# TTT preparation: rotary partner rows fetched by transfers inside SBUF in place of a product with a pair permutation

## The chip, the cores and the metric

The program runs on one core of a Trainium2 chip. Its engines are TensorE (PE in the profile, with its weight loads as PEld), VectorE (DVE), ScalarE (ACT), GpSimd (POOL) and SyncE (SP), which here only issues transfers (DMAs). The metric is device time in microseconds (us) of one execution of the whole program.

## The reference

The program is a small language-model tower over a batch of 4 sequences of 512 tokens with 192 channels: an embedding, attention, a routed feed-forward layer, a test-time-training (TTT) attention layer and a soft mixture of experts. The change lies in the preparation of the TTT layer. There each of 12 heads has 64 channels, and this part of the reference is computed:

```python
h = _layernorm(h)
xqk = x @ wq
XQ = causal_dwconv(xqk, conv_q_w, conv_q_b).reshape(Bx, Sx, H, D)   # 4 taps along the tokens
XK = causal_dwconv(xqk, conv_k_w, conv_k_b).reshape(Bx, Sx, H, D)
XV = (x @ wv).reshape(Bx, Sx, H, D)

def rope(x, cos, sin):
    xr = x.reshape(*x.shape[:-1], D // 2, 2)
    x1, x2 = (xr[..., 0], xr[..., 1])
    return stack([x1 * c - x2 * s, x1 * s + x2 * c], axis=-1).reshape(x.shape)

XQ, XK = rope(XQ, cos, sin), rope(XK, cos, sin)
ttt_lr = sigmoid(einsum('bsd,hd->bhs', x, lr_w) + lr_b[None, :, None])
# the recurrence uses XQ, XK, the target v - k = XV - XK, and the rates
```

The rotary step needs, for each channel, the channel it is paired with (0 with 1, 2 with 3, and so on): its partner.

## The kernel before, in words

`ttt_prepare` keeps channels on the 128 partitions and tokens along the row. One unit of work is one sequence and one pair of heads: 128 channels by 512 tokens of float32. There are 24 units, n = 0 to 23: unit n belongs to sequence n // 6 and head pair n % 6. Each unit has a key half (w = 1) and a query half (w = 0). The orders on all engines are written out by hand as loops over n. The steps of a unit are:

- TensorE projects the unit (`project`, L1083) into one PSUM bank, `X`.
- ScalarE writes the first tap of the convolution of both halves into the buffer `y` (`cy` in the trace; `first_tap`, L1220 for its first four columns and L1221 for the rest). `y` has two slots, so unit n + 1 overwrites what unit n - 1 left.
- VectorE adds the other three taps (`tap`, L1156), six instructions for both halves.
- GpSimd multiplies `y` with the cosines into `r1` (`rope_c`, L1295).
- TensorE multiplies `y` with a 128 by 128 matrix `pair` that swaps neighbouring channels (L1136), into the banks `ROT`.
- VectorE multiplies `ROT` with the signed sines into `r2` (`rope_s`; `partner`, L1163).
- GpSimd adds both into `kT_all` or `qT_all` (`rotated`, L1284).
- TensorE computes the target rows from the layer input and the finished keys (`target`, L1096 to L1098) and transposes the keys into rows (`turn_keys`, L1105). Once per sequence it computes the learning rates (`rates`, L1116).
- ScalarE copies the keys into `krows` (`keys_into_rows`, L1232) and the targets into `rows_` (`into_rows`, L1245).
- SP stores the key rows to memory, two transfers of 256 KB per unit (L1063), and once per sequence the target rows, eight transfers of 196 KB (L1069).

TensorE's loop step n is: projection of unit n + 1, targets and key transposes of unit n - 2, permutation of unit n. VectorE's is: taps of unit n, with the partner products of unit n - 1 in between. ScalarE's is: first taps of unit n + 1, then the rows of unit n - 2. SP waits for the key rows of one unit after the other. Each engine counts its finished steps in one semaphore (`Steps`), and the others wait for a count. The whole preparation is one block; the recurrence, the next stage, begins when all engines and the stores of this block are done.

## Time and profile before

| | |
|---|---|
| device time, median of 3 runs | 1489.01 us (1481.67 to 1489.25) |
| span of the profiled execution, first to last instruction | 1484.4 us |
| time of that execution outside its span | not given by the page |
| TensorE busy over the span | 1329.7 us (90%) |
| VectorE, ScalarE, GpSimd busy | 924.6, 738.7, 372.4 us |
| the stage of the change | from about 385 to 584 us |
| TensorE in the stretch 400 to 568 us | 160.25 of 168.00 us, granted clock 0.95 |

The profile is of one execution. Busy time is the time in which an engine had an instruction under way. A wait is idle time of an engine, put down to what ended it. The granted clock is the share of TensorE's full clock of 2.4 GHz. SPq is the queue from which SP issues transfers: the length of a row there is the time of the issue, and the landing is counted from the issue. Lengths of neighbouring instructions on one engine overlap a little, so the pace of a row of them is read from their starts.

### The profile page before, as it was taken

To read this page: it belongs to the slowest core of one execution; us is meant where nothing else is said; L and a number is where in the kernel's file an instruction comes from. 1 tells how busy PE (TensorE), PEld (TensorE's weight loads), DVE (VectorE), ACT (ScalarE), POOL (GpSimd) and SP (SyncE) were. 2 spreads that over 40 slices of the span, in tenths; PEclk is the share of its full clock that TensorE was granted. 3 is DMA by queue.
4 is the path that set the end of the run, shared out by engine and by line. 5 is a ranking of instruction groups with operands and counts; after the bars stand their busy time and mean duration, and the time that the engine had idled before them with its cause. 6 is when DMAs were issued, how large, how long until landed. Compare 5 with 4: busy or idle time off the path is not lost. (4 is left out here: it accounts for less than half of the span.)

```text
span 1484.4 us, 27693 instructions
## 1 busy us (share of the span) xinstructions
PE 1329.7 (90%) x10115; PEld 913.7 (62%) x10115; DVE 924.6 (62%) x2251; ACT 738.7 (50%) x1539; POOL 372.4 (25%) x424
## 2 busy tenths in 40 slices
PE   4899999798889998899999988898878887889988
PEld 3433333456357776677777767776643443889988
DVE  6578885413577775898888878878757765000001
ACT  1436656131234442788888847676542332434433
POOL 6400000000167775556665600000003223000000
PEclk8989999789889999999999999999879999999999
DMA  3432210000413334434434522121040000599931
GB/s 91 125 88 65 65 49 18 24 1 1 112 45 120 124 123 150 129 92 134 128 100 132 141 58 65 38 61 37 1 139 22 1 0 1 139 253 271 296 94 43
DMA packets 113234, 132.62 MB, mean 89 GB/s; under 512 B 27613, under 2 KB 98892, under 8 KB 113020
## 3 DMA queue, kind: packets, MB, share of 16 engines
q1 hardware_dynamic: 111580, 129.48, 30.9%
q0 software_dynamic: 1536, 1.59, 0.4%
q8 instruction: 72, 1.18, 0.3%
q14 instruction: 46, 0.38, 0.1%
HBM read 91.42 MB, written 37.88 MB: 87 GB/s over the span
## 5 line engine op out<-in xcount | busy, mean ns | idle before, releaser
L2297 POOL TENSOR_TENSOR m_cw<-m_E,m_f 128x1024 f32<-128x1024 f32 x16 | 45.1, 2817 | 358.2 <-DVE m_f L2242 358.2
L637 DVE TENSOR_REDUCE mx<-bank 128x1 f32<-128x512 f32 x192 | 119.5, 681 | 17.4 <-PE bank L559 17.1
L697 ACT ACTIVATE PT<-bank 128x1024 f32<-128x1024 f32 x96 | 94.2, 1022 | 67.9 <-PE bank L575 67.2
L1729 POOL TENSOR_SCALAR r_grD<-gr 32x192 f32<-32x192 f32 x192 | 101.5, 529 | 99.8 <-DVE gr L1623 52.9
L2382 DVE TENSOR_TENSOR x_eo<-bank,b 128x192 f32<-128x192 f32 x32 | 11.4, 358 | 162.7 <-PE bank L2359 162.7
L2348 PE MATMUL bank<-slT,w 96*128 x768 | 93.8, 281 | 7.6 <-DMA b<-in_m_b 3.9
L2370 ACT ACTIVATE x_g<-bank,w 128x128 f32<-128x128 f32 x192 | 53.0, 375 | 95.0 <-PE bank L2348 95.0
L1460 PE MATMUL bank<-r_grD,ek 128*128 128x256 f32 x384 | 100.0, 396 | 0.0
L2348 PEld LDWEIGHTS bank<-slT,w 96*128 96x128 f32 x768 | 91.2, 196 | 10.7 <-issue 10.7
L1460 PEld LDWEIGHTS bank<-r_grD,ek 128*128 128x128 f32 x384 | 67.7, 189 | 9.3
L559 PE MATMUL bank<-K,Q 97*128 97x512 bf16 x192 | 68.0, 405 | 5.4 <-DVE mx L637 3.9
L1673 ACT ACTIVATE r_t<-r_xh,r_cd 128x64 f32<-128x64 f32 x192 | 70.1, 427 | 0.6
L1451 PEld LDWEIGHTS bank<-gr,r_A 128*128 128x128 f32 x384 | 48.3, 193 | 34.3 <-DVE gr L1623 31.7
L2359 PE MATMUL bank<-w,x_g 128*128 128x192 f32 x384 | 67.6, 330 | 0.0
L1295 POOL TENSOR_TENSOR rope_c<-cy,rope 128x512 f32<-128x512 f32 x48 | 59.9, 1269 | 28.3 <-DVE cy L1156 28.3
L2150 PE MATMUL bank<-m_phi,m_xT 96*128 96x512 f32 x128 | 65.6, 643 | 0.8 <-ACT m_xT L2262 0.8
L1451 PE MATMUL bank<-gr,r_A 128*128 128x64 f32 x384 | 57.0, 285 | 9.5 <-DVE gr L1623 5.3
L2359 PEld LDWEIGHTS bank<-w,x_g 128*128 128x128 f32 x384 | 62.5, 192 | 0.7
L2272 ACT ACTIVATE cT<-bank 128x512 f32<-128x512 f32 x32 | 19.1, 597 | 88.1 <-PE bank L2157 88.1
L2166 PE MATMUL bank<-m_dw,m_xs 128*96 128x512 f32 x128 | 59.5, 606 | 0.0
L1702 POOL TENSOR_SCALAR KTz<-kT_all 64x384 f32<-64x384 f32 x68 | 56.9, 837 | 7.9 <-POOL r_grD L1729 5.0
L1136 PE MATMUL bank<-cy,pair 128*128 128x512 f32 x96 | 49.4, 640 | 10.3 <-DVE cy L1156 10.3
(359 smaller groups left out, 3154.0 us busy)
## 6 DMA issues: line engine op xcount, KB each, us to landing
w<-in_m_w SPq DMA_DIRECT2D x32, 579.0 KB, 6.6
w<-in_m_w SPq DMA_DIRECT2D x32, 576.0 KB, 6.1
k_d<-p_krows SPq DMA_DIRECT2D x48, 256.0 KB, 2.8
ek<-k_d SPq DMA_DIRECT2D x32, 384.0 KB
tgt<-c_d SPq DMA_DIRECT2D x33, 196.0 KB
c_d<-p_rows SPq DMA_DIRECT2D x32, 196.0 KB, 2.9
g_d<-gr SPq DMA_DIRECT2D x32, 192.0 KB
o_G<-g_d SPq DMA_DIRECT2D x32, 192.0 KB, 3.0
```

What stands on the lines that cost most here:

```text
L559: t_.matmul(bank, Q[r][0:RA, hd, qt * P:(qt + 1) * P], K[r][0:RA, hd, :], start=True, stop=True)\
L637: v.tensor_reduce(mx[u % 2][:, j // 4, j % 4:j % 4 + 1], slot(f"A{u}.{j}"), AX.X, ALU.max).then_inc(*dve.did(f"max{u}.{j}"))
L697: a.activation(PT[kt % 2][:, 2 * hp:2 * hp + 2, :], STB[s % 2][:, :, :], ACT.Exp, scale=DH ** -0.5)\
L1295: g.tensor_tensor(r1[:, n % 2, w, :], y[:, n % 2, w, :], rope[:, 0, :], ALU.mult).then_inc(*pool.did(f"m{w}.{n}"))
L1451: last = t_.matmul(Z[g][:, i * E1:(i + 1) * E1], A[g][:, i, :], gr[r][:, p * E1:(p + 1) * E1], start=False, stop=True, skip_group_check=True)
L1460: last = t_.matmul(SP_[g][:, i * B * E1:(i + 1) * B * E1], ek[r][:, p, :], grD[g][:, i, :, :].rearrange("p b e -> p (b e)"), start=False, ...
L1673: a.activation(t1[g][:, c], xh[g][:, c], ACT.Identity, bias=cd[g][:, 0, i:i + 1], scale=cd[g][:, 1, i:i + 1])\
L1729: last = g_.tensor_scalar(grD[g][rr, :, b, :], b3(gr[j % RING][rr, cols(g)]), 0.0, None, ALU.bypass)
L2150: last = t_.matmul(lbank(i, hf), xT[i // TB % 2][:, kc, (i % TB) * P:(i % TB + 1) * P], phi[:, kc, sl(hf)], start=(kc == 0), stop=(kc == 1))
L2166: last = t_.matmul(SB_[2 * kc + hf][0:DC, :], xs_of(n)[:, kc * DC:(kc + 1) * DC], dw[n % 2][:, sl(hf)], start=(t == 0), stop=(t == TB - 1) ...
L2348: last = t_.matmul(ps[2 * (i % 2) + c // 3][:, (c % 3) * P:(c % 3 + 1) * P], w1[i][:, kc, c * P:(c + 1) * P], slT[:, kc, bass.ds(q * XE + ...
L2359: last = t_.matmul(bank, gT[r % 2][:, c, :], w2[r][:, c * D:(c + 1) * D], start=(c == 0), stop=(c == HC - 1))
```

## The change

The matrix `pair` goes, and with it its load, its product on TensorE and the banks `ROT`. In its place SP copies the rows of `y` inside SBUF into a new buffer `yp` (`p_yp` in the trace): for each half one transfer moves the odd rows to the even places and one the even rows to the odd places, 64 partitions by 512 float32 each, so four transfers of 128 KB per unit (`swap`). VectorE's partner product reads and writes `yp` in place. The partner products and the sums of a unit move one loop step later (unit n - 2 in step n), and so do targets, key transposes and rows (unit n - 3 in step n, `LAG`). ScalarE's first taps of unit n + 1 wait for the copies of unit n - 1, since these read the slot of `y` that is overwritten. SP's loop step n is now: key stores of unit n - 3 (and with the sixth of a sequence its target stores), then the copies of unit n.

```diff
-        y, r1, r2 = (sb(n, [P, 2, 2, N]) for n in ("cy", "rope_c", "rope_s"))
+        y, r1, yp = (sb(n, [P, 2, 2, N]) for n in ("cy", "rope_c", "p_yp"))
         rows_ = sb("p_rows", [P, TB, 2, CL])
         krows, t15 = [sb(f"p_krows{r}", [P, TB, 2, P]) for r in range(2)], M["r_t15"]
         W0, B0, g2, mean0, blk = M["r_WB"][:, 0, :], M["r_WB"][:, 1, :], M["r_g2"], sb("p_mean0", [P, 2, HP]), M["blk"]
-        ident, pair, ps, kT_all, qT_all = M["ident"], M["pair"], M["ps"], M["kT_all"], M["qT_all"]
-        X, ROT, T, KT, LR = ps[0:2], ps[2:4], ps[4:6], ps[6], ps[7]
+        ident, ps, kT_all, qT_all = M["ident"], M["ps"], M["kT_all"], M["qT_all"]
+        X, T, KT, LR = ps[0:2], ps[4:6], ps[6], ps[7]
+        swapped = [[sem(f"p_swapped{w}{r}") for r in range(2)] for w in range(2)]
+        LAG = 3
...
-        dve = Steps(sem("p_dve"), [s for n in range(B * HP + 1) for s in
-                                   ([f"c11.{n}"] if n in U else []) + ([f"s1.{n - 1}"] if n else [])
-                                   + ([f"c10.{n}"] if n in U else []) + ([f"s0.{n - 1}"] if n else [])
+        rate_at = lambda n: n in U and n % HP == 3
+        dve = Steps(sem("p_dve"), [s for n in range(B * HP + 2) for s in
+                                   ([f"c11.{n}"] if n in U else []) + ([f"s1.{n - 2}"] if n >= 2 else [])
+                                   + ([f"c10.{n}"] if n in U else []) + ([f"s0.{n - 2}"] if n >= 2 else [])
                                    + ([f"c21.{n}", f"c20.{n}", f"c31.{n}", f"c30.{n}"] if n in U else [])])
-        act = Steps(sem("p_act"), [f"y{w}.0" for w in (1, 0)] + [s for n in range(B * HP + 2) for s in
+        act = Steps(sem("p_act"), [f"y{w}.0" for w in (1, 0)] + [s for n in range(B * HP + LAG) for s in
                     ([f"y1.{n + 1}", f"y0.{n + 1}"] if n + 1 in U else [])
-                    + ([f"kr.{n - 2}", f"rw.{n - 2}"] if n - 2 in U else []) + ([f"lr.{rate_of(n)}"] if n % HP == 3 else [])])
-        pe = Steps(sem("p_pe"), ["x.0"] + [s for n in range(B * HP + 2) for s in
-                   ([f"x.{n + 1}"] if n + 1 in U else []) + ([f"T.{n - 2}", f"KT.{n - 2}"] if n - 2 in U else [])
-                   + ([f"lr.{rate_of(n)}"] if n % HP == 3 else [])
-                   + ([f"r1.{n}", f"r0.{n}"] if n in U else [])])
-        pool = Steps(sem("p_pool"), [s for n in range(B * HP + 1) for s in
-                     ([f"z1.{n - 1}", f"z0.{n - 1}"] if n else []) + ([f"m1.{n}", f"m0.{n}"] if n in U else [])])
+                    + ([f"kr.{n - LAG}", f"rw.{n - LAG}"] if n - LAG in U else []) + ([f"lr.{rate_of(n)}"] if rate_at(n) else [])])
+        pe = Steps(sem("p_pe"), ["x.0"] + [s for n in range(B * HP + LAG) for s in
+                   ([f"x.{n + 1}"] if n + 1 in U else []) + ([f"T.{n - LAG}", f"KT.{n - LAG}"] if n - LAG in U else [])
+                   + ([f"lr.{rate_of(n)}"] if rate_at(n) else [])])
+        pool = Steps(sem("p_pool"), [s for n in range(B * HP + 2) for s in
+                     ([f"z1.{n - 2}", f"z0.{n - 2}"] if n >= 2 else []) + ([f"m1.{n}", f"m0.{n}"] if n in U else [])])
...
-                for n in U:
+
+                def swap(w, n):
+                    sp.wait_ge(*dve.at(f"c3{w}.{n}"))
+                    if n >= 2:
+                        sp.wait_ge(*pool.at(f"z{w}.{n - 2}"))
+                    for a in range(2):
+                        sp.dma_start(yp[a:P:2, n % 2, w, :], y[1 - a:P:2, n % 2, w, :]).then_inc(swapped[w][n % 2], 16)
+
+                def keep(n):
...
+                for n in range(len(U) + LAG):
+                    if n - LAG in U:
+                        keep(n - LAG)
+                    if n in U:
+                        for w in (1, 0):
+                            swap(w, n)
...
-                for n in range(len(U) + 2):
+                for n in range(len(U) + LAG):
                     if n + 1 in U:
                         if n:
                             t_.wait_ge(*dve.at(f"c30.{n - 1}"))
                         project(n + 1)
-                    if n - 2 in U:
-                        target(n - 2)
-                        turn_keys(n - 2)
-                    if n % HP == 3:
+                    if n - LAG in U:
+                        target(n - LAG)
+                        turn_keys(n - LAG)
+                    if rate_at(n):
                         rates(rate_of(n))
-                    if n in U:
-                        for w in (1, 0):
-                            t_.wait_ge(*dve.at(f"c3{w}.{n}"))
-                            if n:
-                                t_.wait_ge(*dve.at(f"s{w}.{n - 1}"))
-                            t_.matmul(ROT[w], pair[:, :], y[:, n % 2, w, :], start=True, stop=True).then_inc(*pe.did(f"r{w}.{n}"))
...
                 def partner(w, n):
-                    v.wait_ge(*pe.at(f"r{w}.{n}"))
-                    if n >= 2:
-                        v.wait_ge(*pool.at(f"z{w}.{n - 2}"))
-                    v.tensor_tensor(r2[:, n % 2, w, :], ROT[w], rope[:, 1, :], ALU.mult).then_inc(*dve.did(f"s{w}.{n}"))
-
-                for n in range(len(U) + 1):
+                    v.wait_ge(swapped[w][n % 2], 32 * (n // 2 + 1))
+                    v.tensor_tensor(yp[:, n % 2, w, :], yp[:, n % 2, w, :], rope[:, 1, :], ALU.mult).then_inc(*dve.did(f"s{w}.{n}"))
+
+                for n in range(len(U) + 2):
                     for w in (1, 0):
                         if n in U:
                             tap(1, w, n)
-                        if n:
-                            partner(w, n - 1)
+                        if n >= 2:
+                            partner(w, n - 2)
...
-                for n in range(len(U) + 2):
+                for n in range(len(U) + LAG):
                     if n + 1 in U:
                         a.wait_ge(*pe.at(f"x.{n + 1}"))
-                        if n:
-                            for w in (1, 0):
-                                a.wait_ge(*pe.at(f"r{w}.{n - 1}"))
+                        for w in (1, 0):
+                            if n:
+                                a.wait_ge(swapped[w][(n - 1) % 2], 32 * ((n - 1) // 2 + 1))
                                 a.wait_ge(*pool.at(f"m{w}.{n - 1}"))
-                        for w in (1, 0):
                             first_tap(w, n + 1)
-                    if n - 2 in U:
-                        keys_into_rows(n - 2)
-                        into_rows(n - 2)
-                    if n % HP == 3:
+                    if n - LAG in U:
+                        keys_into_rows(n - LAG)
+                        into_rows(n - LAG)
...
-                    g.tensor_tensor(z_of(w, n), r1[:, n % 2, w, :], r2[:, n % 2, w, :], ALU.add).then_inc(*pool.did(f"z{w}.{n}"))
-
-                for n in range(len(U) + 1):
-                    if n:
+                    g.tensor_tensor(z_of(w, n), r1[:, n % 2, w, :], yp[:, n % 2, w, :], ALU.add).then_inc(*pool.did(f"z{w}.{n}"))
+
+                for n in range(len(U) + 2):
+                    if n >= 2:
                         for w in (1, 0):
-                            rotated(w, n - 1)
+                            rotated(w, n - 2)
```

On SP before, around the end of a sequence (`k_d` are the stores of key rows, `c_d` those of target rows; `p_krows0` and `p_krows1` are the two slots of `krows`):

```order
L1063 DMA k_d<-p_krows0 128x4x128 [waits p_act]
L1063 DMA k_d<-p_krows0 128x4x128
L1063 DMA k_d<-p_krows1 128x4x128 [waits p_act]
L1063 DMA k_d<-p_krows1 128x4x128
L1069 DMA c_d<-p_rows 128x392 [waits p_act]
L1069 DMA c_d<-p_rows 128x392 x7
```

The same place after, with the copies `p_yp<-cy` of one unit:

```order
L1072 DMA k_d<-p_krows1 128x4x128 [waits p_act]
L1072 DMA k_d<-p_krows1 128x4x128
L1078 DMA c_d<-p_rows 128x392 [waits p_act]
L1078 DMA c_d<-p_rows 128x392 x7
L1066 DMA p_yp<-cy 64x512 [waits p_pool,p_dve]
L1066 DMA p_yp<-cy 64x512
L1066 DMA p_yp<-cy 64x512 [waits p_pool,p_dve]
L1066 DMA p_yp<-cy 64x512
L1072 DMA k_d<-p_krows0 128x4x128 [waits p_act]
L1072 DMA k_d<-p_krows0 128x4x128
```

The copies of a unit stand behind two key stores and, at this place, behind eight target stores too; the first of the copies waits for VectorE's last tap and for GpSimd's sum that read the slot before.

On ScalarE before, one loop step: first taps of both halves (L1220, L1221), key rows and target rows (L1232, L1245):

```order
L1220 ACTIVATE cy<-cb_k 128x4 [waits p_pe,p_pool]
L1221 ACTIVATE cy<-bank,cb_k,cw_k 128x508
L1220 ACTIVATE cy<-cb_q 128x4
L1221 ACTIVATE cy<-bank,cb_q,cw_q 128x508
L1232 ACTIVATE p_krows0<-bank,r_t15 128x4x64 [waits p_kst0,p_pe]
L1232 ACTIVATE p_krows0<-bank,r_t15 128x4x64
L1245 ACTIVATE p_rows<-bank 128x8x64 [waits p_pe]
```

The same step after:

```order
L1228 ACTIVATE cy<-cb_k 128x4 [waits p_pool,p_swapped10,p_pe]
L1229 ACTIVATE cy<-bank,cb_k,cw_k 128x508
L1228 ACTIVATE cy<-cb_q 128x4 [waits p_pool,p_swapped00]
L1229 ACTIVATE cy<-bank,cb_q,cw_q 128x508
L1240 ACTIVATE p_krows0<-bank,r_t15 128x4x64 [waits p_kst0,p_pe]
L1240 ACTIVATE p_krows0<-bank,r_t15 128x4x64
L1253 ACTIVATE p_rows<-bank 128x8x64 [waits p_pe]
```

The order is the same, but each half's first tap now waits for its copies by a semaphore of its own (`p_swapped10`: key half, slot 0), where before both waited for TensorE's count, which also covered the permutation.

## Rows read from the trace of the kernel before

**Rows 1.** Windows: length, busy by engine, granted clock, DMA share, GB/s.

```profile
424.00:566.00 142.00, 142.00 (x809) 102.70 (x808) 107.67 (x165) 61.71 (x150) 102.53 (x82) 1.00 0.35 113
```

**Rows 2.** Timeline of one unit on TensorE: start, length, what.

```profile
479.77 1.88 PE L1136 MATMUL bank<-cy,pair 128*128 128x512 f32 x4
...
481.49 1.88 PE L1083 MATMUL bank<-t_xT,p_wq 96*128 96x512 f32 x4
...
486.32 1.88 PE L1136 MATMUL bank<-cy,pair 128*128 128x512 f32 x4
```

**Rows 3.** Who waited for whom, 424 to 566 us: total, times, longest.

```profile
DVE rope_s L1163 <- PE bank L1136: 33.5, 21, 3.1
```

**Rows 4.** Timeline, GpSimd: the key sums of units 4 and 22.

```profile
440.57 1.27 POOL L1284 TENSOR_TENSOR kT_all<-rope_c,rope_s 128x512 f32<-128x512 f32 x1 [0.89 <-DVE rope_s L1163]
...
563.86 1.27 POOL L1284 TENSOR_TENSOR kT_all<-rope_c,rope_s 128x512 f32<-128x512 f32 x1 [0.90 <-DVE rope_s L1163]
```

**Rows 5.** Timeline, VectorE: first tap of units 1 and 2, last tap of unit 23.

```profile
409.56 0.74 DVE L1156 SCALAR_TENSOR_TENSOR cy<-bank,cw_k,cy 128x509 f32<-128x509 f32 x1
...
414.70 0.73 DVE L1156 SCALAR_TENSOR_TENSOR cy<-bank,cw_k,cy 128x509 f32<-128x509 f32 x1
...
566.86 0.74 DVE L1156 SCALAR_TENSOR_TENSOR cy<-bank,cw_q,cy 128x511 f32<-128x511 f32 x1
```

**Rows 6.** Timeline, ScalarE and the DMA queue, units 4 to 7.

```profile
456.19 0.19 ACT L1220 ACTIVATE cy<-cb_q 128x4 f32<-128x4 f32 x1
...
456.28 0.76 ACT L1221 ACTIVATE cy<-bank,cb_q,cw_q 128x508 f32<-128x508 f32 x1
...
458.53 0.84 ACT L1232 ACTIVATE p_krows<-bank,r_t 128x256 f32<-128x256 f32 x2 [1.49 <-PE bank L1105]
...
459.39 0.91 SPq L1063 DMA_DIRECT2D k_d<-p_krows  x2
...
460.35 4.48 SPq L1069 DMA_DIRECT2D c_d<-p_rows  x8
```

**Rows 7.** Issue lengths, ns min/median/max: key stores; stores from 64 partitions.

```profile
L1063 SPq DMA_DIRECT2D k_d<-p_krows x48: 359/440/1475, 424.8 to 576.5; - x48
...
L136 SPq DMA_DIRECT2D qk_d<-a_parts x24: 574/620/782, 45.1 to 83.2; - x24
```

**Rows 8.** DMA listing of the whole span: KB each, us to landing.

```profile
k_d<-p_krows SPq DMA_DIRECT2D x48, 256.0 KB, 2.8
...
Q<-mparts SPq DMA_DIRECT2D x24, 4.0 KB, 1.7
...
eo_all<-x_eo SPq DMA_DIRECT2D x128, 24.0 KB, 5.7
```

**Rows 9.** DMA, 424 to 566 us: GB/s in 40 slices; packets, MB, share.

```profile
GB/s 142 6 148 0 87 65 132 18 148 0 246 355 154 22 125 0 148 5 148 11 137 56 346 298 55 144 4 42 106 78 74 131 19 189 371 191 5 150 0 148
...
q1 hardware_dynamic: 25632, 15.83, 35.1%
```

**Rows 10.** Timeline: VectorE and GpSimd, each with two SBUF inputs.

```profile
570.54 0.62 DVE L1188 TENSOR_TENSOR r_g<-r_g 128x384 f32<-128x384 f32 x1
...
572.70 1.01 DVE L1197 TENSOR_TENSOR r_WB<-r_WB,p_mean 128x384 f32<-128x384 f32 x2
...
569.47 1.27 POOL L1284 TENSOR_TENSOR kT_all<-rope_c,rope_s 128x512 f32<-128x512 f32 x1
570.70 1.58 POOL L1284 TENSOR_TENSOR qT_all<-rope_c,rope_s 128x512 f32<-128x512 f32 x1
```

**Rows 11.** Timeline: two products on GpSimd, and the permutation on a cold TensorE.

```profile
414.17 3.78 PE L1136 MATMUL bank<-cy,pair 128*128 128x512 f32 x4 [6.80 <-DVE cy L1156]
414.20 2.49 POOL L1295 TENSOR_TENSOR rope_c<-cy,rope 128x512 f32<-128x512 f32 x2 [0.64 <-DVE cy L1156]
```

**Rows 12.** Timeline: first instruction of the next stage on the DMA queue.

```profile
584.35 0.69 SPq L1357 DMA_DIRECT2D tgt<-c_d  x1
```

**Rows 13.** Windows: a later stage at lower TensorE load.

```profile
860.00:1100.00 240.00, 204.36 (x1501) 164.07 (x1499) 186.54 (x385) 147.91 (x251) 0.00 (x0) 0.95 0.16 44
```

More of the change, by code:

```diff
@@ L122, in _ @@
                 sp.dma_start(wv[:, :, :], ins["WvT"].rearrange("(k p) n -> p k n", p=DC)).then_inc(weights, 16)
-                sp.dma_start(M["pair"][:, :], ins["c_pair"]).then_inc(consts, 16)
                 sp.dma_start(M["blk"][:, :], ins["c_blk"]).then_inc(consts, 16)
@@ L140, in _ @@
                         attention_rows(sp, M, b - 1)
-                sp.wait_ge(consts, 96)
+                sp.wait_ge(consts, 80)
                 sp.wait_ge(phi_out, 32)
@@ L1256, in _ @@
                     first_tap(w, 0)
-                for n in range(len(U) + 2):
+                for n in range(len(U) + LAG):
                     if n + 1 in U:
                         a.wait_ge(*pe.at(f"x.{n + 1}"))
-                        if n:
-                            for w in (1, 0):
-                                a.wait_ge(*pe.at(f"r{w}.{n - 1}"))
+                        for w in (1, 0):
+                            if n:
+                                a.wait_ge(swapped[w][(n - 1) % 2], 32 * ((n - 1) // 2 + 1))
                                 a.wait_ge(*pool.at(f"m{w}.{n - 1}"))
-                        for w in (1, 0):
                             first_tap(w, n + 1)
-                    if n - 2 in U:
-                        keys_into_rows(n - 2)
-                        into_rows(n - 2)
-                    if n % HP == 3:
+                    if n - LAG in U:
+                        keys_into_rows(n - LAG)
+                        into_rows(n - LAG)
+                    if rate_at(n):
                         sigmoids(rate_of(n))
@@ L2455, in program @@
         sb = lambda n, s, d=F32: ctx.enter_context(nc.sbuf_tensor(n, s, d))
-        M = {"h": sb("h", [P, TILES, D]), "ident": sb("ident", [P, P]), "pair": sb("pair", [P, P]),
+        M = {"h": sb("h", [P, TILES, D]), "ident": sb("ident", [P, P]),
              "blk": sb("blk", [P, P])}
@@ L2500, in host_constants @@
     ident = np.eye(P, dtype=np.float32)
-    pair = np.zeros((P, P), np.float32)
-    pair[i ^ 1, i] = 1.0
     blk = (i[:, None] // 16 == i[None, :] // 16).astype(np.float32)
@@ L2517, in host_constants @@
     rope = np.stack([np.tile(c, (2, 1)), np.tile(s, (2, 1))], 1).astype(np.float32)
-    return {"c_same": same, "c_prev": prev, "c_inv": inv, "c_rope": rope, "c_spread": spread.reshape(E0, CE * P), "c_rank8": rank8, "c_ident": ident, "c_pair": pair, "c_blk": blk}
+    return {"c_same": same, "c_prev": prev, "c_inv": inv, "c_rope": rope, "c_spread": spread.reshape(E0, CE * P), "c_rank8": rank8, "c_ident": ident, "c_blk": blk}
 def layout(inputs):
```

## The prediction

> **What bounds the kernel now.** I read the windows first: between 424 and 566 us, the regular part of the preparation of the test-time-training (TTT) layer, TensorE is busy for 142.00 of 142.00 us at full clock (2.4 GHz), while VectorE has 108, GpSimd 103 and ScalarE 62 us [rows 1]. Then the timeline gives the period: from one permutation product to the next is 6.55 us, of which the permutation takes 1.72 (481.49 - 479.77) and everything else on TensorE (projection, targets, key transposes) 4.83 (486.32 - 481.49) [rows 2]. The waits agree: VectorE stands 33.5 us in its partner products for the permutation [rows 3]. So TensorE bounds this loop, and the product that goes is on the path. The 18 steps from unit 4's key sum to unit 22's take 563.86 - 440.57 = 123.3 us [rows 4]; 18 x 6.55 is 117.9, and the other 5.4 are the learning-rate products, 1.8 us each time, that come three times in it.
>
> **What takes over.** Without the permutation the engines would allow:
> - TensorE 4.83 us a unit.
> - VectorE: eight instructions (six taps, two partner products) from the first tap of unit 1 to that of unit 2 take 5.14 us [rows 5]. The count is the same after; only the operand of the partner product comes from SBUF in place of PSUM.
> - GpSimd 5.0: two products in 2.49 and two sums of 1.27 [rows 10, 11].
>
> If nothing else came, the step would fall to 5.1 us or a little more. But the new transfers stand in SP's queue, and there they are in a round. In one step ScalarE does the first taps of unit n+1, which wait for the partner copies of unit n-1 (they read the buffer it overwrites), and after them the key rows of unit n-3. SP's order is: wait for those key rows, issue their two stores, and only then issue the four partner copies of unit n. These release ScalarE's first taps of unit n+2, behind which stand the key rows that SP waits for next. So each step holds, end to end: first tap, key rows, two key stores, four copies, landing. Priced:
> - First tap of the query half, with its four-element copy: 456.19 to 457.04, 0.85 us; key rows 0.84 [rows 6].
> - From the end of the key rows to the last landing. By issue: two stores 0.91 [rows 6], three copies to the last one's start, 1.7 for landing as a small SBUF to SBUF copy has it [rows 8], and its data. The trace has no 64-partition SBUF copy; its issue lies between 0.36 (shortest key store) and 0.62 (stores from 64 partitions) [rows 7]; I take 0.5, so 0.91 + 1.5 + 1.7 + 0.4 = 4.5. By bytes: the 16 engines moved 15.83 MB in 142 us at a share of 35.1%, so 0.318 MB/us when they move [rows 9]. A round moves two stores of 0.262 MB and four copies of 0.131, 1.05 MB, 3.3 us, and with 1.7 us of latency 5.0. The same sum for the key stores alone, 1.7 + 1.65 - 0.46 = 2.9, fits their 2.8 [rows 8]. The larger decides: 5.0.
> - Hand-overs, my estimate: 0.1.
>
> The sum is 0.85 + 0.84 + 5.0 + 0.1 = 6.8 us a step, a little more than the 6.55 of now: the round replaces the permutation as the bound. Ends: if copies issue in 0.36 and need half the engines' time of a store, 0.91 + 1.08 + 1.7 + 0.35 = 4.0 and the step 5.8; if they need twice a store's time per byte, 1.7 + 1.65 + 3.3 = 6.65 and the step 8.4; if they land in the 5.7 us of copies beside full queues [rows 8], 0.91 + 1.8 + 5.7 = 8.4 and the step 10.2. I take 6.8, since the nearest rows, the stores of this very loop, carry it.
>
> **Target stores.** Every sixth unit SP issues eight stores of 0.2 MB, 4.48 us of issue [rows 6] and 1.61 MB, 5.0 us at the same rate. Now they cover nothing on the path. After, they stand between key stores and copies, and the round has no slack: 5 us each, for units 5, 11 and 17, is 15 us. (Those of unit 23 have no copies behind.) The 5.4 us of learning-rate products vanish in TensorE's new idle time (6.8 - 4.83 = 2.0).
>
> **The partner product with two SBUF inputs.** The rows show what it meets: at 570.54 VectorE multiplies two SBUF operands while GpSimd adds two; it takes 0.62, the same shape later 0.5 each, and GpSimd's next sum takes 1.58 in place of 1.27 [rows 10]. So they hold each other up by some 0.3 us at most here. Two partner products a step: 5.14 + 0.6 = 5.7, still below 6.8, so it costs nothing inside the loop while the round binds, and it is next in line when it does not. The Trainium skill's page "SBUF - State Buffer", section "Who interferes with whom", says that a VectorE instruction with two SBUF inputs and a GpSimd instruction that reads SBUF exclude each other, the later one waiting for the whole of the first. It speaks against this change, since before only one input was in SBUF; the trace agrees in kind, and by the full rule it is rival 3.
>
> **The sum.** Start: VectorE's first tap of unit 1 stays at 409.56, as it comes behind the weight preparation. Six taps (3.9), then steps of up to 5.7, put that of unit 4 at about 424.6. First taps of unit 4 and key rows of unit 0 end at about 425, the first round's copies land at 430, and unit 5 starts at 431. Then 18 x 6.8 = 122.4 and 15 for the target stores: unit 23 starts at 568.4 and its last tap ends 5.7 later, 574.1. Before it ended at 567.60 [rows 5]: +6.5. What an earlier start gains is in this already. Tail: before, 16.75 us from there to the next stage at 584.35 [rows 12]. After, one more step lies between: GpSimd has five instructions of 1.25 ahead of the last key sum's end in place of two or three (+2.6), TensorE then has less left (-0.8), rest as before: +2. In all +8.5 us on a span of 1484.4. The page gives no other time of the profiled execution; the median of the runs shown is 1489.0, 4.6 above this span, and I add to it: 1497.5, say 1498. The permutation matrix's load at the start (64 KB, one issue of SP) goes too; nothing there waits for it alone, so nothing.
>
> TensorE is busy 71% in the new loop. After 6.8 us without work the same four records took 3.78 in place of 1.88 us [rows 11, 2], the lower level of its clock; a stage with 204 of 240 us busy keeps 0.95 [rows 13]. In regular steps the gap is 2 us and I expect 1.0; beside the target stores it will fall, off the path.
>
> **Rivals.**
> 1. Faster rate, no change (0.22). For: one slice of the loop moved 371 GB/s [rows 9]. Then 1.05 MB take 2.8, the round 6.3; 18 x 0.5 and 3 x 0.5 less is -10.5, so -2: 1487. Against: the mean while moving is 318. The Trainium skill, "DMA: Bandwidth & Descriptors", section "Where 436 GB/s comes from", has 435 GB/s as the limit between SBUF and SBUF; by it bytes no longer decide but issue does, and the result is the same 6.3.
> 2. Clearly faster (0.13): the copies issue and land at the low end, 5.8 a step, VectorE's pace. Mechanism: SP's round falls below 5.8, the removed 1.72 us count in part. 18 x 1.0 and 3 x 0.5 less: -19.5 + 8.5 = -11, so 1478. It decides from a round under 6.2 us.
> 3. VectorE and GpSimd exclude each other in full (0.08): each partner product waits a whole 1.27 us, 5.14 + 2.54 = 7.7 a step, 0.9 x 18 = 16 more: 1514. For: rows 10. Against: there both lost only 0.3. In it I count a TensorE that stays near the lower clock.
> 4. Copies slow in the engines (0.15): half partitions, behind the key stores in one queue. A step of 7.6, +14: 1512; at the far end 8.4, 1527. Against: nothing seen in the trace for 2 KB rows.
>
> **Numbers.** Forecast as summed: 0.42, its own range 1490 to 1506. A measurement of this kernel tells 0.5%, 7.4 us, from no change. Faster by more: 0.12 of rival 2 and 0.04 of rival 1, 0.16. Same: 0.18 of rival 1, 0.01 of rival 2 and 0.13 of the forecast, 0.32. Slower: the rest of the forecast 0.29 and rivals 3 and 4, 0.52. The range goes from 1479 (half of rival 2 left out) to 1519 (the upper half of rival 4 left out).
>
> **What would show it.** Right: step 6.6 to 7.0 us in the regular stretch; ScalarE's first taps waiting for a DMA (the partner copies), SP's wait on the key rows, and almost no idle time between key rows and their stores; three steps longer by 5 us behind target stores; TensorE near 70% busy there at clock 1.0; partner products longer than 0.69 us now and then. Wrong: a step under 6.2 with VectorE never idle (rival 2), partner products near 2 us (rival 3), landings over 3.5 us in regular steps (rival 4). If the first taps wait for TensorE or GpSimd, the round was not the bound and the reasoning fails as a whole.

## The result and the profile after

The changed kernel takes 1504.57 us (median of 9 runs) against 1489.01 us of the kernel before (the median of its 9 runs too); the ratio is 1.0117, with a 95% interval of 1.0076 to 1.0158. One of the nine runs after, 1519.48 us, is 1.7% above the fastest, and the ratio leaves it out as slow. The kernel is slower by 17 us by the ratio and by 15.6 by the medians; the forecast was 1498 us, about 9 slower. The profiled execution has a span of 1502.8 us, 18.4 above the 1484.4 of before. All of it lies in the stage of the change. Counted from the first issue of the weight load `p_wq` (385.21 us before, 383.86 after) to the first load of the next stage, the stage lasted 199.14 us and now 218.27, 19.1 more; the rest of the program took 0.7 us less.

The windows of the changed kernel show the same stretch as [rows 1] (columns: stretch, its length, busy time of PE, PEld, DVE, ACT, POOL with instructions, granted clock, DMA share, GB/s):

```profile
424.00:566.00 142.00, 120.10 (x683) 92.20 (x682) 115.22 (x148) 54.20 (x133) 97.08 (x76) 0.87 0.49 168
```

TensorE fell from 142 to 120 us busy, so it bounds the loop no longer, but no other engine is full: VectorE has 115 of 142. With every engine idle for a part, a round of waits is the thing to look for. The waits of 430 to 570 us name it (engine and line that waited, what ended the wait, us in total, times, longest):

```profile
ACT cy L1228 <- issue: 52.0, 10, 9.5
DVE cy L1166 <- ACT cy L1229: 28.5, 15, 6.4
POOL kT_all L1291 <- DVE p_yp L1171: 28.2, 16, 6.0
```

VectorE's 33.5 us of waiting for the permutation [rows 3] is gone. It now waits for ScalarE's first taps, and ScalarE's own wait is the 52.0 us put down to "issue". Other such waits of ScalarE are put down to TensorE (21.8 us) or to the copies (7.8). Three neighbours have the same length, whatever is named:

```profile
484.98 0.21 ACT L1228 ACTIVATE cy<-cb_k 128x4 f32<-128x4 f32 x1 [3.52 <-issue]
491.61 0.20 ACT L1228 ACTIVATE cy<-cb_k 128x4 f32<-128x4 f32 x1 [3.54 <-PE bank L1114]
498.18 0.21 ACT L1228 ACTIVATE cy<-cb_k 128x4 f32<-128x4 f32 x1 [3.53 <-DMA p_yp<-cy]
```

L1114 is a product of the targets, which no first tap waits for; the projection that it does wait for (L1099) and GpSimd's products from the slot had ended 2.9 us and more before. So TensorE's name is not a sign of it here, and what is left of the conditions of the first tap is the landing of the copies. One step of the timeline shows the same. The DMA queue and ScalarE:

```profile
487.60 0.92 SPq L1072 DMA_DIRECT2D k_d<-p_krows  x2
488.62 2.46 SPq L1066 DMA_DIRECT2D p_yp<-cy  x4
494.19 0.92 SPq L1072 DMA_DIRECT2D k_d<-p_krows  x2
```

```profile
492.56 0.20 ACT L1228 ACTIVATE cy<-cb_q 128x4 f32<-128x4 f32 x1
492.68 0.76 ACT L1229 ACTIVATE cy<-bank,cb_q,cw_q 128x508 f32<-128x508 f32 x1
493.33 0.83 ACT L1240 ACTIVATE p_krows<-bank,r_t 128x256 f32<-128x256 f32 x2
```

Read as a round: key stores from 487.60 to the first copy at 488.62, 1.02 us; three copies of 0.61 to the start of the last, 1.84; landing 2.1 (the median of the transfers' own row below), which gives 492.56, where ScalarE's query tap begins; first tap 0.77; key rows 0.86 to the next store at 494.19. The sum is 6.59, and that is the step. The rows of the new transfers (issue in ns min/median/max, first and last start; then landing in us):

```profile
L1066 SPq DMA_DIRECT2D p_yp<-cy x96: 465/592/1260, 400.8 to 582.0; - x96
...
DMA to landing us min/median/max: 2.0/2.1/9.6
```

The rows of the products that read them, and of GpSimd's key sums (ns min/median/max):

```profile
L1171 DVE TENSOR_TENSOR p_yp<-p_yp,rope x48: 674/1375/1793, 414.1 to 585.2; 128x512 f32<-128x512 f32 x48
...
L1291 POOL TENSOR_TENSOR kT_all<-rope_c,p_yp x24: 1261/1267/1722, 416.0 to 586.4; 128x512 f32<-128x512 f32 x24
```

The partner product took 677 to 693 ns at 128x512 before, all 48 of them, with its one SBUF input; now the median is 1375 and the longest 1793. In 43 of the 48 a GpSimd instruction was under way when the product started, and each of these products ended 0.55 to 0.57 us after that instruction's end: VectorE had waited for the whole of it.

At a sequence's end the eight target stores stand in the round:

```profile
462.71 0.92 SPq L1072 DMA_DIRECT2D k_d<-p_krows  x2
463.67 4.48 SPq L1078 DMA_DIRECT2D c_d<-p_rows  x8
468.60 2.39 SPq L1066 DMA_DIRECT2D p_yp<-cy  x4
474.36 0.94 SPq L1072 DMA_DIRECT2D k_d<-p_krows  x2
```

That step is 11.65 us, 5.0 over the regular one; the other two are 11.09 and 12.72, together 15.6 over.

The end of the stage (VectorE, then the queue), which answers to [rows 5, 12]: the last tap ends at 580.73, and the next stage begins 21.40 us later, where it was 16.75. The four partner products take 6.34 us together.

```profile
580.00 0.73 DVE L1166 SCALAR_TENSOR_TENSOR cy<-bank,cw_q,cy 128x511 f32<-128x511 f32 x1
580.66 6.34 DVE L1171 TENSOR_TENSOR p_yp<-p_yp,rope 128x512 f32<-128x512 f32 x4
```

```profile
602.13 0.69 SPq L1364 DMA_DIRECT2D tgt<-c_d  x1
```

### The profile page after: what moved, and what is told of

Its sections match the earlier page's. It is cut to its first block and busy times, and to the rows that moved or that the text cites. A ratio compares the mean times of both kernels' runs of the same rounds, so it can differ in the third digit from the quotient of the medians.

```text
span 1502.8 us, 27550 instructions
## 1 busy us (share of the span) xinstructions
PE 1313.6 (87%) x10019; PEld 911.8 (61%) x10019; DVE 950.9 (63%) x2251; ACT 738.2 (49%) x1539; POOL 378.1 (25%) x424
## 3 DMA queue, kind: packets, MB, share of 16 engines
q1 hardware_dynamic: 119116, 142.00, 32.2%
## 5 line engine op out<-in xcount | busy, mean ns | idle before, releaser
L1099 PE MATMUL bank<-t_xT,p_wq 96*128 96x512 f32 x96 | 62.1, 783 | 38.8 <-DVE cy L1166 38.8
L1166 DVE SCALAR_TENSOR_TENSOR cy<-bank,cw_k,cy 128x509 f32<-128x509 f32 (+2 forms) x72 | 53.1, 738 | 33.7 <-ACT cy L1229 33.7
L2279 ACT ACTIVATE cT<-bank 128x512 f32<-128x512 f32 x32 | 19.1, 597 | 89.8 <-PE bank L2164 89.8
```

Of the source, the lines that this page charges most:

```text
L1099: last = t_.matmul(X[n % 2], wq[:, kc, p_of(n) * P:(p_of(n) + 1) * P], xT[0:DC, kc, of(q_of(n))], start=(kc == 0), stop=(kc == 1))
```

## The experiments

"Stage" is the length defined above: 199.1 us before, 218.3 after. "Step" is the time from one unit's first VectorE tap to the next one's. Totals of single runs also hold what the rest of the program does (1284.5 us after, 1271.1 in the run with few fills, 1293.8 in the first experiment's), so single runs are compared by the stage. No version was profiled twice, so how much the stage itself varies from run to run is not known; a difference of 1 or 2 us counts here only where the steps that make it are seen.

**1. Copies ahead of the key stores.** SP's order alone is changed:

```diff
                 for n in range(len(U) + LAG):
-                    if n - LAG in U:
-                        keep(n - LAG)
                     if n in U:
                         for w in (1, 0):
                             swap(w, n)
+                    if n - LAG in U:
+                        keep(n - LAG)
```

> SP issues the partner copies of a unit ahead of the key and target stores of the step, so that no store and no wait for key rows stands in the round of copies, first taps and key rows. Theory A (the round bounds the loop): the regular step falls from 6.6 us to the pace of VectorE with its short hold-ups, about 5.7 to 6.0, and the 5 us behind each of three groups of target stores go; the stage (first to next stage's first issue, 218.3 us) becomes about 18 x 0.7 + 15 = 28 shorter, 190. Theory B (VectorE and GpSimd excluding each other bound it, since a partner product now takes 1.2 us in the mean in place of 0.69): the regular step stays at 6.5 to 6.7 and only the 15 us behind the target stores go, stage about 203.

Measured: 1483.3 us, stage 187.7, 30.6 shorter. Regular steps are 5.56 to 6.01, mostly 5.81, those at the target stores 8.06, 6.67 and 7.96. Queue and VectorE in one such step:

```profile
487.02 2.39 SPq L1066 DMA_DIRECT2D p_yp<-cy  x4
489.45 1.96 SPq L1072 DMA_DIRECT2D k_d<-p_krows  x2
492.86 2.39 SPq L1066 DMA_DIRECT2D p_yp<-cy  x4
```

```profile
487.57 0.73 DVE L1166 SCALAR_TENSOR_TENSOR cy<-bank,cw_k,cy 128x509 f32<-128x509 f32 x1
...
493.41 0.73 DVE L1166 SCALAR_TENSOR_TENSOR cy<-bank,cw_k,cy 128x509 f32<-128x509 f32 x1
```

So the round through SP's queue was what bounded the changed kernel. With it open, VectorE bounds, with no wait before its taps. Its step now carries the exclusion, as the text calls it from here on: VectorE's product with two SBUF inputs and a GpSimd instruction hold each other up. GpSimd's key sum has a median of 1716 ns there in place of 1267, and the step is 5.81 where eight instructions undisturbed take 5.14.

**2. Sines in PSUM.** ScalarE copies the sines once into the free bank 2, and the partner product reads them there, so that it has one SBUF input:

```diff
+                a.activation(SIN, rope[:, 1, :], ACT.Copy).then_inc(sined, 1)
...
-                    v.tensor_tensor(yp[:, n % 2, w, :], yp[:, n % 2, w, :], rope[:, 1, :], ALU.mult)
+                    v.tensor_tensor(yp[:, n % 2, w, :], yp[:, n % 2, w, :], SIN, ALU.mult)
```

> The order is that of the changed kernel, but the sines are copied once into a free PSUM bank, so that the partner product has one SBUF and one PSUM input. Both theories: partner products fall from 1.2 us (mean) to 0.69 and the sums after them to 1.27. Theory A (the round bounds): the regular step stays at 6.6 us and the stage at 213 to 218, VectorE idle over 1 us a step waiting for ScalarE's first taps. Theory B (the exclusion bounds): the regular step falls to about 5.3, the stage by 15 us or more to 203 or less.

Measured: 1502.1 us, stage 211.7. The products of this run:

```profile
L1174 DVE TENSOR_TENSOR p_yp<-p_yp,bank x48: 676/678/689, 415.4 to 581.0; 128x512 f32<-128x512 f32 x48
```

The exclusion is gone completely (GpSimd's sums 1257 to 1283 ns as well), and the regular step is 6.58 to 6.61, the same as with it. So it did not bound the regular steps. But the stage is 6.6 us shorter: 1.0 up to unit 0's key stores, 3.7 in the loop, 2.0 from unit 23's first tap on. The 3.7 are three long steps that are not there (10.2, 7.1 and 7.2 us, now 6.9, 6.6 and 6.6), less 1.2 us that the steps at the target stores are longer; that the exclusion made those long steps is not shown.

**3. Both.** 

> Copies ahead of the stores and the sines in PSUM. Theory A: as copies first, 5.2 to 5.7 us a step. Theory B: the fall comes from this pair alone or from the sines alone. Both: step 5.2 to 5.4, VectorE's own pace, unless TensorE stays at its lower clock (its 4.83 us of work would be up to 9.7), stage 175 to 182 us against 199 of the kernel before, so 17 to 24 us faster than it.

Measured: 1457.8 us, ratio to the kernel before 0.982 (0.978 to 0.987), stage 175.0. It beats both kernels, by 1.8% against the one before. VectorE goes from one unit to the next in 5.13:

```profile
437.04 0.73 DVE L1167 SCALAR_TENSOR_TENSOR cy<-bank,cw_k,cy 128x509 f32<-128x509 f32 x1
442.17 0.74 DVE L1167 SCALAR_TENSOR_TENSOR cy<-bank,cw_k,cy 128x509 f32<-128x509 f32 x1
```

That is its eight instructions and nothing else (5.14 in [rows 5]). The steps at the target stores are 8.8, 7.4 and 8.8. Each edit alone brought 30.6 and 6.6, together 43.3: the second is worth more once VectorE bounds.

**4. Target stores behind the copies of their step.** The eight `c_d` stores leave `keep` and follow `swap` of the same step:

```diff
                     if n in U:
                         for w in (1, 0):
                             swap(w, n)
+                    if n - LAG in U:
+                        keep_targets(n - LAG)
```

> Only the eight target stores of a sequence move behind the copies of their step; the two key stores stay ahead. The prediction's term says 5 us for each of three groups, 15 in all: the stage falls from 218 to about 203 and the regular step stays 6.6. If the stores cost by their bytes in the shared engines rather than by their place in the queue, the following copies land late all the same and under 5 us come back.

Measured: 1498.5 us, stage 205.2, 13.1 shorter, regular step 6.6. The queue, where the key stores at 475.25 now come 1.2 us behind the end of the key rows at 474.04:

```profile
468.24 2.45 SPq L1066 DMA_DIRECT2D p_yp<-cy  x4
470.73 4.47 SPq L1081 DMA_DIRECT2D c_d<-p_rows  x8
475.25 1.10 SPq L1072 DMA_DIRECT2D k_d<-p_krows  x2
```

Of the 13.1 us, 11.1 lie between the first taps of units 5 and 23, where the target stores had cost 15.6, and 1.8 behind them. Not all comes back, since a target store still costs something from its new place: ScalarE's next target rows wait for it to land, and the step there is 8.9 us.

```profile
477.60 0.60 ACT L1258 ACTIVATE p_rows<-bank 128x512 f32<-128x512 f32 x1 [3.56 <-DMA c_d<-p_rows]
```

**5. Half the bytes.** Each copy moves 256 of the 512 tokens; the partner rows of the other tokens stay zero, so that part of the rotary step is left out.

```diff
-                        sp.dma_start(yp[a:P:2, n % 2, w, :], y[1 - a:P:2, n % 2, w, :]).then_inc(swapped[w][n % 2], 16)
+                        sp.dma_start(yp[a:P:2, n % 2, w, 0:N // 2], y[1 - a:P:2, n % 2, w, 0:N // 2]).then_inc(swapped[w][n % 2], 16)
```

> The changed kernel with the copies moving only the first 256 of the 512 tokens of each row, same number of transfers and same waits; the other half of the partner rows stays zero, so this part of the rotary step is left out. Issue theory (the round is set by the issue of two stores and four copies and a fixed landing time): the regular step stays at 6.5 to 6.6 us, and the stage of 218.3 us shortens by under 4 us. Byte theory (the 16 DMA engines' rate sets the round, 1.05 MB a step): 0.26 MB less at 0.318 MB/us is 0.8 us a step, regular step 5.8, and the stage some 15 us shorter.

Measured: 1504.7 us, regular step 6.42 to 6.48, stage 214.8 (-3.5). The issue theory holds, the byte theory asked for 5.8.

**6. Twice the transfers.** The same bytes in eight copies; the waits for them count 64 in place of 32:

```diff
-                        sp.dma_start(yp[a:P:2, n % 2, w, :], y[1 - a:P:2, n % 2, w, :]).then_inc(swapped[w][n % 2], 16)
+                        for c in range(2):
+                            cols = slice(c * N // 2, (c + 1) * N // 2)
+                            sp.dma_start(yp[a:P:2, n % 2, w, cols], y[1 - a:P:2, n % 2, w, cols]).then_inc(swapped[w][n % 2], 16)
```

> The changed kernel with each of the four copies of a unit split in two of 256 tokens: eight transfers, the same bytes. Issue theory (the round is issues in a row and one landing, 0.61 us from one copy's issue to the next): four more issues, 2.4 us, of which 0.1 comes back as the last copy is smaller; regular step 6.6 + 2.3 = 8.9 us. Byte theory (the DMA engines' rate sets the round): the step stays at 6.6 to 7.0.

Measured: 1552.6 us, stage 262.0, regular step 8.97 to 9.02, where 8.9 was expected:

```profile
495.65 0.92 SPq L1074 DMA_DIRECT2D k_d<-p_krows  x2
496.67 5.02 SPq L1068 DMA_DIRECT2D p_yp<-cy  x8
504.67 0.92 SPq L1074 DMA_DIRECT2D k_d<-p_krows  x2
```

Half the bytes took 0.15 us off a step, twice the transfers put 2.4 on it. A copy costs this round its issue; its bytes are nearly free.

**7. The later step alone.** The kernel before, permutation kept, with targets, key rows and their stores one loop step later (the loop of ScalarE is changed in the same way); the partner products stay where they were:

```diff
-                    if n - 2 in U:
-                        target(n - 2)
-                        turn_keys(n - 2)
+                    if n - LAG in U:
+                        target(n - LAG)
+                        turn_keys(n - LAG)
```

> The kernel before with one part of the change alone: targets, key transposes, rows and their stores one loop step later; the permutation product stays. My theory: the loop is bound by TensorE, whose work per step is the same, so step 6.55 as before and only the tail gets longer by what it has left after the last unit's key sum, stage 199.1 + 0 to 4 us. Rival (the later step alone costs a whole step, since the pipeline is one stage deeper): stage +5 to +7.

Measured: 1484.6 us, stage 200.2 (+1.0), step 6.55. The last tap comes 2.1 us earlier in the stage, and the tail is 3.1 longer (19.88 in place of 16.75):

```profile
560.24 0.74 DVE L1158 SCALAR_TENSOR_TENSOR cy<-bank,cw_q,cy 128x511 f32<-128x511 f32 x1
```

```profile
580.86 0.69 SPq L1359 DMA_DIRECT2D tgt<-c_d  x1
```

So of the 19.1 us the later targets alone have 1, and the copies with what hangs on them, the later partner products among it, 18.

**8. The version of experiment 3 (version 3 from here on) with two target stores a sequence in place of eight.**

```diff
-                        for t in range(TB):
-                            for hh in range(2):
-                                sp.dma_start(M["c_d"][b, hh, t * P:(t + 1) * P, :], rows_[:, t, hh, :]).then_inc(cst, 16)
+                        for hh in range(2):
+                            sp.dma_start(M["c_d"][b, hh].rearrange("(t k) n -> k t n", t=TB), rows_[:, :, hh, :]).then_inc(cst, 16)
```

> The version with copies ahead of the key stores and the sines in PSUM (stage 175.0 us; steps of 8.8, 7.4 and 8.8 us at the three target stores against 5.14 otherwise), with the target rows of a sequence stored by two transfers of 0.8 MB in place of eight of 0.2 MB. Issue theory (what the target stores cost is SP's time in issuing eight transfers, 4.5 us): the three long steps fall to under 6.5 us and the stage to 168 to 170. Byte theory (the copies wait in the DMA engines behind 1.61 MB): the steps stay at 7.4 to 8.8 and the stage at 174 to 176, or gets longer as one transfer's parts stand ahead of the copies in every engine.

Measured: 1465.0 us, stage 178.5, 3.5 longer; the first and the last of the long steps stay, at 8.70 and 8.77, and the middle one becomes three of 6.2 to 6.3. The issue theory falls. The byte theory has the direction, but neither names the wait that the trace of version 3 shows. ScalarE's target rows of the next sequence wait for the target stores to land, since there is one buffer for them, and VectorE then waits 3.58 us for the first taps behind them, nearly the whole excess of that step (8.79 over 5.14). (0.85 of it is a wait of the first tap itself, behind the rows; what ended that one is not shown.)

```profile
458.02 0.60 ACT L1257 ACTIVATE p_rows<-bank 128x512 f32<-128x512 f32 x1 [4.61 <-DMA c_d<-p_rows]
...
461.23 0.75 DVE L1167 SCALAR_TENSOR_TENSOR cy<-bank,cw_k,cy 128x509 f32<-128x509 f32 x1 [3.58 <-ACT cy L1233]
```

Fewer issues do not shorten that landing: in the run with two stores the same waits are 4.36 and 3.49 us. Whether a second buffer would take them away was not tried.

**9. Few fills on TensorE.** Useless products ahead of TensorE's wait, 8 in step 1, 2 in step 2, 1 in each later one:

```diff
                         if n:
+                            fill(t_, ps[3], ident, {1: 8, 2: 2}.get(n, 1))
                             t_.wait_ge(*dve.at(f"c30.{n - 1}"))
```

> The changed kernel with products of no use on TensorE into a free bank ahead of its wait in each step (8 in step 1, 2 in step 2, 1 in each later one), so that it idles less. Clock theory (the start and the steps of 7.1 to 8.9 us outside the target stores come of TensorE at its lower level: 3.78 us at the start for work of 1.9): granted clock near 1.0 from 424 us on, unit 0's key stores up to 3.8 us earlier, steps outside the target stores all 6.5 to 6.7, stage 5 to 9 us shorter than 218.3. Rival (these steps are long because of the DMA queue, where TensorE's clock has slack): clock up, step list unchanged within 1 us in all, stage 217 to 219, or longer if the added products delay what is needed.

Measured: 1492.3 us, stage 219.4. The granted clock rose from 0.87 to 0.95 over 424 to 566 us, and the long steps outside the target stores remained (7.8 and 7.97 among them). The rival's numbers nearly came (its stage was 217 to 219), but the test is not clean. After a longer idle time one projection still ran at the lower level, and the key rows behind it waited for TensorE:

```profile
477.45 3.78 PE L1099 MATMUL bank<-t_xT,p_wq 96*128 96x512 f32 x4 [3.73 <-DVE cy L1167]
```

```profile
485.79 0.84 ACT L1241 ACTIVATE p_krows<-bank,r_t 128x256 f32<-128x256 f32 x2 [1.13 <-PE bank L1121]
```

**10. More fills.** The same line with `{1: 16, 2: 6, 3: 0, 4: 0, 9: 0, 10: 8, 15: 5, 16: 8, 22: 3}.get(n, 3)`.

> The changed kernel with products of no use in TensorE's idle stretches: 16 in step 1, 6 in step 2, 8 in steps 10 and 16, 5 in step 15, 3 in most others, none in steps 3, 4 and 9. Clock theory (a projection at the lower level takes 3.7 in place of 1.9 us, the targets and key transposes behind it are late, and the key rows that close the round wait for them): no projection over 2.3 us behind unit 3, key rows never waiting for TensorE from unit 1 to 20, the steps outside the target stores 6.5 to 6.8, unit 0's key stores 2 us or more earlier than 45.1 us into the stage, stage 210 to 214 against 218.3. Rival (the two-input exclusion alone makes the long steps): projections short and the long steps still there, stage 217 or more.

Measured: 1518.0 us, stage 225.4, clock 0.99, and beside steps of 6.6 to 6.9 us several of 7.36 to 7.43 and two of 9.9 and 9.5. I had mis-sized the fill: three take 2.58 us (0.86 each), and with TensorE's 4.83 that is 7.41; TensorE is busy for 142.00 of the 142 us from 424 on, so it bounded those steps. (A fill has two records: the six below are three fills.) So this run says nothing on the long steps. The start is readable all the same: at clock 1.00 in 400 to 424 us the step from unit 4 to 5 is 8.10 us in place of 8.86, and it is 8.10 in the run with few fills too.

```profile
491.19 2.74 PE L58 MATMUL bank<-ident 128*128 128x512 f32 x6
493.77 1.88 PE L1099 MATMUL bank<-t_xT,p_wq 96*128 96x512 f32 x4
```

**11. Version 3 with fills at the start only** (`{1: 16, 2: 6}.get(n, 0)`).

> The version with copies ahead of the key stores and sines in PSUM (1457.8 us, ratio 0.982, stage 175.0), with 16 useless products in step 1 and 6 in step 2. Clock theory: TensorE enters the loop at its upper level, unit 0's key stores come 1 to 2 us earlier, stage 173 to 174, the regular step stays at VectorE's 5.14. Rival (VectorE already bounds the start there): stage 175 as it is, ratio 0.980 to 0.985.

Measured: 1456.7 us (median of 4 runs, 1449.9 to 1474.8), ratio 0.977 (0.967 to 0.988), stage 175.0, the same as version 3 (175.0). The clock of 400 to 424 us is 1.00 in place of 0.61, and the stage gained nothing by it. That is the rival's number, but not its reason. The step from unit 4 to 5 fell from 6.83 to 5.13 us; the one from unit 2 to 3 rose from 5.51 to 6.80, since the projection of unit 2 stood behind the fills until 412.59:

```profile
407.44 5.31 PE L58 MATMUL bank<-ident 128*128 128x512 f32 x12
412.59 1.88 PE L1100 MATMUL bank<-t_xT,p_wq 96*128 96x512 f32 x4
```

By unit 5 0.3 us is left, and the longer steps further on take it back.

## Why the prediction was right or wrong

**The mechanism was right.** The kernel became slower and for the reason given. TensorE's product came off the path, and the round of key rows, stores, copies, landing and first tap took its place, at 6.6 us against the 6.8 forecast. Experiment 1 takes the round apart and the step falls; experiment 2 removes the exclusion and the step stays. Inside the round one choice was wrong, and that the number held is in part luck. I let bytes decide (5.0 us from key rows to last landing) over issue (4.5). The runs 5 and 6 show that issue decides: 1.02 + 1.84 + 2.1 = 4.96. My issue sum was short because copies issue 0.61 us apart and not 0.5, and because 0.10 us lies between the stores and the first copy; the two errors nearly met. The Trainium skill, "DMA: Bandwidth & Descriptors", section "Where 436 GB/s comes from", has 435 GB/s as the limit between SBUF and SBUF, by which bytes would not decide; the runs agree that they do not (rival 1 had this, but with a round of 6.3, too cheap an issue). Rivals 2 and 4 fell: no step from unit 4 on under 6.4, landings of 2.1. One of my signs failed: TensorE was to be 71% busy at clock 1.0, and it is 85% busy at 0.87.

**The target stores** were put at 15 us and cost 15.6; moving them gave 11.1 back in the loop and 13.1 in the stage.

**What was mis-sized** is what lies around the regular steps. Counted in the stage, against the forecast's own times:

| term | forecast | measured | more |
|---|---|---|---|
| first tap of unit 1, into the stage | 24.35 | 25.54 | +1.2 |
| units 1 to 4 | 15.0 | 16.6 | +1.6 |
| unit 4 to 5 | 6.4 | 8.9 | +2.5 |
| units 5 to 23, regular steps (18 x 0.2 less) | 122.4 | 118.8 | -3.6 |
| their target stores | 15.0 | 15.6 | +0.6 |
| their long steps | 0 | 5.1 | +5.1 |
| unit 23 to its last tap | 5.7 | 6.3 | +0.6 |
| tail | 18.75 | 21.4 | +2.65 |

Together +10.6, the difference between the 8.5 forecast and 19.1. The total is off by 7 us only: I had added 4.6 us for what lies outside the span, where the changed kernel has 1.8, and the rest of the program took 0.7 less. Neither was foreseen.

- **The exclusion.** I took 0.3 us a product from [rows 10], where the two engines met only at an edge. In the loop they meet for longer: up to 1.1 over 0.69. The rows had the rule in them: GpSimd's second sum there ends 1.12 us after VectorE's product (572.28 against 571.16), and in the loop each GpSimd instruction that starts under such a product ends 1.12 to 1.14 after it. The Trainium skill, "SBUF — State Buffer", section "Who interferes with whom", has them exclude each other, and the trace agrees with the full rule, not with my reduced one. It was still hidden by the round in the regular steps, as I said, but not at the start and at the end, where experiment 2 gives 1.0 and 2.0 us back. Rival 3 had the right rule and the wrong step, for its 7.7 counted two full waits each time; the step with VectorE bound is 5.81 (experiment 1), near the 5.7 that I had for it.
- **Long steps.** The longest, from unit 14 to 15, is 10.2 us and has most of the 5.1. In the round behind it, from the key stores at 494.19 to those at 503.06, the projection runs at TensorE's lower level and the key rows that close the round wait 2.16 us for the transposes behind it, which makes 2.3:

```profile
493.74 3.70 PE L1099 MATMUL bank<-t_xT,p_wq 96*128 96x512 f32 x4 [1.96 <-DVE cy L1166]
501.56 0.60 PE L1121 MATMUL bank<-ident,kT_all 128*128 128x128 f32 x4
```

```profile
502.20 0.84 ACT L1240 ACTIVATE p_krows<-bank,r_t 128x256 f32<-128x256 f32 x2 [2.16 <-PE bank L1121]
```

 I had said that the clock would fall only beside target stores, off the path. It was on it here. (The same idle time of 1.96 us stood ahead of two earlier projections, which took 2.26 and 2.71 us.) The other part is that two key stores took 2.35 us to issue in place of 0.92, in this same step, and 1.48 and 1.60 in two more (7.1 and 7.2 us), 2.7 us together:

```profile
503.06 2.35 SPq L1072 DMA_DIRECT2D k_d<-p_krows  x2
```

 What lengthens an issue stays open. The exclusion is not needed for it: experiment 2 has no such issue in its loop, but version 3, which has the sines in PSUM too, has a single key store of 1.41 us, and the kernel before has one of 1.48 [rows 7]. That a full clock would give back the 2.3 is read from the trace and not shown, since neither run with fills isolates it.
- **Start.** The +1.2 up to unit 1's first tap is not the copies' doing: the run of experiment 7, which has none, has 25.2 us there. Unit 4 to 5 is long because unit 0's key rows waited for TensorE, at clock 0.50 in 400 to 424 us. The fills brought 0.8 of the 2.5 us (experiments 9 and 10); the rest stays at full clock too.

```profile
428.13 0.84 ACT L1240 ACTIVATE p_krows<-bank,r_t 128x256 f32<-128x256 f32 x2 [2.16 <-PE bank L1121]
```

- **Tail.** I counted +2 and got +4.65, and I had followed the wrong sum. I counted GpSimd's instructions up to the key sum of unit 23. That sum does come later, 7.4 us behind the last tap in place of 3.1, but the targets of unit 23 start only at 8.9, behind those of unit 22 on TensorE. Unit 22's key sum was done 2.5 us ahead of the last tap, and now, one step later, it ends 4.0 us behind it. So its targets start 4.09 us after the last tap in place of 1.21, +2.9; without the exclusion it is 3.2 (experiment 2). Then they and their transposes take 4.86 us in place of 3.12, +1.7, as many of them run at TensorE's lower level, 0.64 us for two in place of 0.39. From there on the two kernels take the same time. Before:

```profile
568.81 0.39 PE L1096 MATMUL bank<-p_wv,t_xT 96*128 96x128 f32 x2
```

 After:

```profile
584.82 0.49 PE L1112 MATMUL bank<-p_wv,t_xT 96*128 96x128 f32 x2 [2.28 <-POOL kT_all L1291]
...
586.49 0.64 PE L1112 MATMUL bank<-p_wv,t_xT 96*128 96x128 f32 x2
...
589.88 0.84 ACT L1240 ACTIVATE p_krows<-bank,r_t 128x256 f32<-128x256 f32 x2 [5.97 <-PE bank L1121]
```

 With the permutation kept, the later targets alone lengthen the tail by 3.1 us, for then those of three units in place of two stand behind the last tap (experiment 7).

The total of 1504.6 is inside the stated range of 1479 to 1519 and inside the forecast's own of 1490 to 1506, near its end.

## What to carry to other kernels

When a product is replaced by transfers, price the queue they are issued from as a round: every issue that stands between the wait and the transfer counts in full, so the transfers that release an engine go ahead of the stores that release nobody, and in the round four copies beat eight of the same bytes. Do not carry this over to stores outside the round: there two in place of eight brought nothing (experiment 8), for what counted was their landing. When an operand moves from PSUM to SBUF, look at whether GpSimd works at the same time, and put the other operand into PSUM if a bank is free. Ask for the regular step and for the start, the odd steps and the end apart: here the first was right to 0.2 us and the others held the whole error. Around the last unit, follow each unit's chain to the end and not only the last one's.

## What was not expected of the hardware

- A copy of 64 partitions by 2 KB inside SBUF lands in 2.1 us, one of 1 KB rows in 2.0; issued in a row from SP they start 0.61 us apart.
- A 128x512 float32 product on VectorE with both inputs in SBUF took up to 1.79 us beside GpSimd, and 0.68 us, never more than 0.69, with one of them in PSUM.
- The lower clock of the changed stage (0.50 granted in 400 to 424 us, 0.87 in 424 to 566) cost, as far as the trace shows, at three places: by the readings above 2.3 us in one long step, 0.8 at the start and 1.7 in the tail. The regular steps came out at 6.6 us all the same, and at 0.99 with useless products the stage was 7 us longer, for these products themselves were the bound.
